# Gated cross-attention and ternary feed-forward: scores as 32-row by 64-column products, biases in packs, another order in the first and last row

### What does this kernel compute?

```python
def attention(h, ctx, mask):                # h = layernorm(x); 16 heads of 32
    q, k, v = h @ Wq.T + bq, ctx @ Wk.T + bk, ctx @ Wv.T + bv
    s = clip(q @ k.T / sqrt(32), -50, 50)   # per head, 512 x 64
    p = softmax(where(mask, s, -50))
    d = clip(residual_scale, 0, 0.3) * ((p @ v) @ Wo.T + bo)
    return layernorm(d) * ln_gamma + ln_beta

def bit_linear(x, w, b):
    x_dq = round to 255 levels, scale from the row's largest |x|
    w_dq = round(w / mean|w|) clipped to -1, 0, 1, times mean|w|
    return x_dq @ w_dq.T + b

x = x + tanh(g_xattn) * attention(layernorm(x), ctx, mask)
y = layernorm(x)
x = x + tanh(g_ffn) * bit_linear(silu(bit_linear(y, gate_w, gate_b)) * bit_linear(y, val_w, val_b), out_w, out_b)
```

### What does the change do?

A head's scores become products of 32 rows (one head's features) by 64 columns (one head's keys), written to either half of a bank's partitions. Heads are stored swapped in pairs in every second block of 128 (the loads of Wq, Wk and their biases do that, in five transfers each where there was one), so that eight products of two blocks fall on eight different places of the array; the key tile is no longer block-diagonal. Scores come in two steps of two blocks, with 13 down products between, and write other banks. Gate and val biases of columns 1024 to 2047 come from a second pack of 32-row products issued after the third column block; VectorE adds only the val bias of the last one. Where it fits, the pack starts the output projection's bias too. In the first row the output weight is loaded and summed in another order, with a hand-written order for its first two tiles. In the last row VectorE makes the hidden codes of earlier tiles, and the last down product is cut in two halves of columns.

```diff
+BO_ROW = 3 * GROUP
...
-            return (psA[1], psA[0], psO, psT)[j % 4] if row is FIRST + 1 else (psA[1], psG[0], psA[0], psG[1], psA[1], psG[0], psV[0], psG[1])[j]
+            first, later = (psA[1], psA[0], psO, psT) + tuple(bank[0:4]), (psA[1], psG[0], psG[1], psT, psA[1], psG[0], psG[1], psV[0])
+            return (first if row is FIRST + 1 else later)[j]
+        def query_bank(prev, m):
+            return (psA[1], psT if prev else psA[0])[m % 2]
...
         def biased_by_vector(t, n):
-            return t != 2 and n >= 2
+            return t != 2 and n == NCH - 1
+        def quant_by_vector(t, att, pre):
+            return not att or not pre and t == NT - 1
...
+            def swapped(dst, src, s):
+                two = dst.rearrange("p (r e) n -> p r e n", e=2), src.rearrange("p (r e) n -> p r e n", e=2)
+                sp.dma_start(two[0][:, :, 0, :], two[1][:, :, 0, :]).then_inc(s, 16)
+                for i in range(HPC):
+                    to, head = slice(HD * i, HD * (i + 1)), slice(HD * (i ^ 1), HD * ((i ^ 1) + 1))
+                    sp.dma_start(two[0][to, :, 1, :], two[1][head, :, 1, :]).then_inc(s, 16)
...
-                for i in range(HPC):
-                    e = i % 2
-                    head = slice(HD * i, HD * (i + 1))
-                    sp.dma_start(kcur[head, :, e * T:(e + 1) * T], keys[head, :, row, :]).then_inc(k_loaded.sem, 16)
+                sp.dma_start(kcur[:, :, :], keys[:, :, row, :]).then_inc(k_loaded.sem, 16)
...
+                    wait(sp, pv_done, 0, NT)
+                    load_w(2, 2)
+                    load_w(2, 3)
                     sp.wait_ge(s_wtr, 4)
                     load_w(2, 0)
...
                     sp.wait_ge(s_wtr, 6)
                     load_w(2, 1)
...
-                    sp.wait_ge(s_wtr, W_GROUPS)
-                    load_w(2, 2)
-                    sp.wait_ge(s_wtr, W_GROUPS + 4)
-                    load_w(2, 3)
...
                     for g, ps, w, done, used in ((0, psG[i % 2], wg, g_done, silu_done),
                                                  (1, psV[i % 2], wv, v_done, hid_ready)):
-                        if i >= 2:
+                        by_vector = g and biased_in_vector(t, i)
+                        begun = i < 2 or i == 3 and not by_vector
+                        if not begun:
                             wait(pe, used, b, m - 2)
-                        last_bias = i >= 2 and not (g and biased_by_vector(t, i))
                         for k in range(KC):
-                            ins = M.matmul(ps[:], xqT[:, t % 2, k, :], w[:, k, cols], start=(i >= 2 and k == 0),
-                                           stop=(k == KC - 1 and not last_bias))
-                        if last_bias:
-                            at = 2 * g + i - 1
-                            ins = M.matmul(ps[:], inv_rows[:, t % 2, :], bias_parts[:, at * CW:(at + 1) * CW],
-                                           start=False, stop=True)
-                        ins.then_inc(done.sem, 1)
+                            ins = M.matmul(ps[:], xqT[:, t % 2, k, :], w[:, k, cols], start=(not begun and k == 0),
+                                           stop=(k == KC - 1 and i != 2))
+                        if i != 2:
+                            ins.then_inc(done.sem, 1)
+                    if i == 2:
+                        more_biases(t)
...
+                def more_biases(t):
+                    def bias(r, ps, **marks):
+                        part = slice(GROUP * r, GROUP * (r + 1))
+                        return M.matmul(ps[:], inv_rows[part, t % 2, :], bias_parts[part, CW:2 * CW], **marks)
+                    wait(pe, silu_done, b, NCH * t + 2)
+                    if not biased_in_vector(t, NCH - 1):
+                        wait(pe, hid_ready, b, NCH * t + 2)
+                    elif bo_ahead(t):
+                        wait(pe, d_ready, a if t == NT - 1 else b, (2, 3, None, 1)[t])
+                    bias(0, psG[0], start=False, stop=True).then_inc(g_done.sem, 1)
+                    bias(1, psG[1], start=True, stop=False)
+                    bias(2, psV[0], start=False, stop=True).then_inc(v_done.sem, 1)
+                    if not biased_in_vector(t, NCH - 1):
+                        bias(3, psV[1], start=True, stop=False)
+                    elif bo_ahead(t):
+                        M.matmul(psA[0][:], ones_b16[BO_ROW:, :], bo[BO_ROW:, :], start=True, stop=False)
...
-                    if m >= 2:
-                        wait(pe, p_ready, a, 2 * m - 2)
+                        if b is FIRST:
+                            pe.wait_ge(s_up, 5)
+                        else:
+                            wait(pe, silu_done, b, 2 * NCH)
                     elif b is FIRST:
-                        if m == 1:
-                            pe.wait_ge(s_up, 5)
-                    elif m == 0:
-                        wait(pe, silu_done, b, NCH + 3)
+                        pe.wait_ge(s_free_dve, len(BY_VECTOR))
                     else:
-                        wait(pe, d_ready, b, 3)
-                        wait(pe, silu_done, b, 2 * NCH)
-                    if m == KC - 1 and b is not FIRST:
                         wait(pe, hid_ready, b, NCH + 3)
+                        wait(pe, p_ready, a, 3)
                     terms = ((0, 0), (0, 1), (1, 0))
                     for n, (k_part, q_part) in enumerate(terms):
-                        for h in range(2):
-                            pair = slice(h * P // 2, (h + 1) * P // 2)
-                            ins = M.matmul(score_bank(a, 2 * m + h)[:], kcur[pair, k_part * KC + m, :],
-                                           q_parts[pair, q_part, m, :], start=(n == 0), stop=(n == len(terms) - 1))
+                        for m in (2 * s, 2 * s + 1):
+                            for r in range(HPC):
+                                head, e = slice(HD * r, HD * (r + 1)), (r + m) % 2
+                                ins = M.matmul(score_bank(a, 2 * m + r // 2)[e * T:(e + 1) * T, :],
+                                               kcur[head, k_part * KC + m, :], q_parts[head, q_part, m, :],
+                                               start=(n == 0), stop=(n == len(terms) - 1))
...
+                def first_tile():
+                    gate_val(0, 0)
+                    pe.wait_ge(*copied(1, W_GROUPS - 2))
+                    weight_total(2)
+                    query(0)
...
                     if att and t == 1:
-                        for m in range(KC):
-                            scores(m)
-                            if finish and m in BETWEEN_SCORES:
-                                down(*last, BETWEEN_SCORES[m])
+                        for s in range(2):
+                            if finish and not s:
+                                down(*last, range(0, DOWN_AT_SCORES[0]))
+                            scores(s)
+                            if finish:
+                                down(*last, range(*DOWN_AT_SCORES[s:s + 2]))
...
+                    if ffn and quant_by_vector(t, att, pre) and not (end and t == NT - 1):
+                        quant(t)
...
-            for q in (0, 2, 1, 3):
-                pe.wait_ge(s_end_T[q // 2], q % 2 + 1)
-                for k in range(q * KC, (q + 1) * KC):
-                    ins = M.matmul(psA[0][:], hidT[(NT - 1) % 2][:, k, :], wo2[:, k, :], start=(k == 0),
-                                   stop=(k == FC - 1))
-            ins.then_inc(s_end_o, 1)
+            for h, (_, cols) in enumerate(END_PIECES[1:]):
+                for q in (0, 2, 1, 3):
+                    if h == 0:
+                        pe.wait_ge(s_end_T[q // 2], q % 2 + 1)
+                    for k in range(q * KC, (q + 1) * KC):
+                        ins = M.matmul(psA[h][:, cols], hidT[(NT - 1) % 2][:, k, :], wo2[:, k, cols], start=(k == 0),
+                                       stop=(k == FC - 1))
+                ins.then_inc(s_end_o, 1)
...
-BETWEEN_SCORES = {1: range(0, 10), 2: range(10, 16)}
+DOWN_AT_SCORES = (0, 13, 16)
```

More of the change, by code:

```diff
@@ L755, in body @@
                     if update:
-                        update_start(*ahead(b, t, 1))
+                        if not (att and t == 2):
+                            update_start(*ahead(b, t, 1))
+                        root(*ahead(b, t, 1), 0)
                     if pre:
@@ L777, in body @@
                         c_low(a, 3)
+                    if att and t == 1:
+                        update_start(b, t + 2)
                     if pre and t != 2:
@@ L990, in first_row, with second_tile @@
                     round_w(1, 2)
-                    sum_abs(2, 0)
+                    sum_abs(2, 3)
                     act.wait_ge(s_vd, 16)
                     wait(act, v_loaded, 0, 16 * 2)
-                    for g in range(0, W_GROUPS, 2):
-                        weight_copy(1, g)
+                    weight_copy(1, 0)
+                    weight_copy(1, 2)
```

(161 more changed lines are left out.)

184 lines of the change are left out of this document (82 added, 102 removed).

### What did one profiled run look like?

The page is one execution under the profiler, slowest core; times in us unless marked ns, Lnnn a source line. Parts: engine busy times, 40 slices in busy tenths (PEclk is TensorE's granted clock), DMA queues, the critical chain, the costliest instruction groups (busy, mean ns, idle before and its releaser), DMA issues.

```text
span 739.1 us, 13613 instructions
## 1 busy us (share of the span) xinstructions
PE 689.7 (93%) x4333; PEld 331.5 (45%) x4333; DVE 592.5 (80%) x1243; ACT 505.7 (68%) x668; POOL 311.6 (42%) x482
## 2 busy tenths in 40 slices
PE   4999657779999999999999999999999999999996
PEld 4435435344544354445444544444444444444443
DVE  6896698488787988888887888788878877778865
ACT  4485778689657866786578767786679656855563
POOL 4310315223654356435734474446534643354530
PEclk9999885999999999999999999999999999999999
DMA  8874525312653266335443544336433632263213
GB/s 330 246 243 151 118 90 155 102 31 56 129 132 71 70 126 127 77 85 114 107 106 85 112 101 114 85 85 128 100 74 75 149 71 56 52 129 83 56 43 72
DMA packets 170323, 80.09 MB, mean 108 GB/s; under 512 B 149496, under 2 KB 149788, under 8 KB 169647
## 3 DMA queue, kind: packets, MB, share of 16 engines
q1 hardware_dynamic: 170286, 79.64, 44.5%
HBM read 37.85 MB, written 10.56 MB: 66 GB/s over the span
## 4 chain that ended last, share of the span: by engine, by line
PE 77%; DVE 9%; ACT 5%; DMA 4%; issue 3%; POOL 0%; SPq 0%; DVEq 0%; ACTq 0%
PE psum L1747 26%; PE psum L1781 22%; PE psum L1772 13%; PE psum L1845 5%; PE psum L1824 3%; PE psum L1751 2%; DMA arena<-in_L_xattn_Wq 2%; DMA extra<-in_L_ffn_out_w 1%; PE psum L1739 1%; PE psum L2001 1%; ACT arena L913 1%; PE psum L1988 1%; PE psum L1759 1%; DVE hmax L1259 1%; PE psum L1700 1%
## 5 line engine op out<-in xcount | busy, mean ns | idle before, releaser
L1747 PE MATMUL psum<-ternary,xqT 128*128 128x512 f16 x1024 | 246.3, 381 | 1.5 <-ACT arena L873 1.5
L1747 PEld LDWEIGHTS psum<-ternary,xqT 128*128 128x128 f16 x1024 | 96.1, 98 | 119.3 <-issue 9.3
L1772 PE MATMUL psum<-ternary,arena 128*128 128x512 f16 x496 | 116.1, 379 | 2.9 <-DMA arena<-arena 2.9
L680 POOL TENSOR_TENSOR rstd<-var_e,minus_half 128x1 f32<-128x1 f32 x64 | 39.8, 622 | 182.4 <-DVE var_e L1297 92.4
L873 ACT ACTIVATE arena<-psum,dequant 128x512 f32<-128x512 f32 x128 | 86.2, 679 | 40.8 <-PE psum L1751 26.6
L881 ACT ACTIVATE arena<-arena,round_c,hscale 128x1024 f32<-128x1024 f32 x62 | 73.7, 1239 | 15.1 <-DVE hscale L1271 15.1
L1781 PE MATMUL psum<-wo_hi,arena 128*128 128x512 f16 x256 | 81.4, 379 | 0.0
L1259 DVE TENSOR_REDUCE hmax<-arena 128x1 f32<-128x1024 f32 x64 | 77.5, 1211 | 0.5
L1781 PE MATMUL psum<-arena,wq_hi 128*128 128x512 f16 x256 | 77.2, 383 | 0.2
L1254 DVE SCALAR_TENSOR_TENSOR arena<-psum,dequant,arena 128x512 f32<-128x512 f32 x80 | 59.5, 745 | 17.9 <-ACT arena L873 15.6
L1772 PEld LDWEIGHTS psum<-ternary,arena 128*128 128x128 f16 x496 | 45.8, 98 | 59.9 <-issue 10.5
(11 more groups left out here) (216 smaller groups left out, 1233.4 us busy)
## 6 DMA issues: line engine op xcount, KB each, us to landing
arena<-in_x SPq DMA_DIRECT2D x64, 256.0 KB, 2.8
out<-arena SPq DMA_DIRECT2D x31, 256.0 KB, 2.3
arena<-in_L_ffn_gate_w SPq DMA_DIRECT2D x4, 1024.0 KB, 12.9
arena<-in_L_ffn_out_w SPq DMA_DIRECT2D x3, 1024.0 KB, 4.9
ternary<-in_L_ffn_val_w SPq DMA_DIRECT2D x2, 1024.0 KB, 11.2
arena<-arena SPq DMA_TRANSPOSE x90, 3.1
ternary<-in_ctx SPq DMA_DIRECT2D x1, 1024.0 KB, 5.5
ternary<-in_L_xattn_Wk SPq DMA_DIRECT2D x1, 1024.0 KB, 8.0
```

The source lines that it names most:

```text
L1747: ins = M.matmul(ps[:], xqT[:, t % 2, k, :], w[:, k, cols], start=(i >= 2 and k == 0), stop=(k == KC - 1 and not last_bias))
L1772: ins = M.matmul(psO[:], hidT[t % 2][:, k, :], wo2[:, k, :], start=(k == 0), stop=(k == FC - 1))
```

### How fast was the old version?

| | us |
|---|---|
| median of three runs | 740.93 |
| the profiled execution's own time | 740.9 |
| span of its trace | 739.1 |
| TensorE busy | 689.7 (93%) |
| VectorE busy | 592.5 (80%) |
| ScalarE busy | 505.7 (68%) |
| GpSimd busy | 311.6 (42%) |
| mean granted TensorE clock | 0.974 |

### Faster or slower?

Change in run time: -2.4%.

The changed kernel takes 722.7 us (median of four runs, 721.18 to 723.76) where the kernel before takes 740.87 us: ratio 0.9758, 95% interval 0.9736 to 0.9780. Run again beside other kernels on another occasion it took 721.89 us, ratio 0.9743 (0.9708 to 0.9778). The profiled execution took 723.76 us, its span is 721.9 us against 739.1 us.

What follows compares the result with a forecast made beforehand. The prediction took TensorE to set the pace in the steady rows, busy 74.94 of 75 us. It summed 740.9 - 12.5 (rows) - 6 (first row) - 1.5 (last row) = 721 us, range 710 to 732 us.

Steps and rivals of the forecast that it cites:

- Scores: Score products in steady rows: eight 32-row products run at once instead of two 64-row ones, taking 1.0 us off a row.
- the limit on it: Score products: some 35 ns for each further product, by which 48 take 1.7 to 2.0 us a row.
- the six slots: Score products of a row: eight at once would need six slots of 0.22 us, 1.3 us.
- the way to a slower kernel: Products sharing 32 rows not side by side, switching adding as much: scores 5.2 us a row, 749 us; slower 0.05.
- Biases: Steady rows: thirteen bias products go, 2.8 us; four packs come, 1.7 us; net 1.1 us off a row.
- New waits: Steady rows: exponentials get less time before the next tile, scores wait for their tile's last silu; 0.3 us charged, a guess.
- First row: First row: output weights load after six transpose groups, not twelve; 6 us of their 10.80 us transfer wait comes off.
- Last row: Last row: codes on VectorE, and the halved last product letting part of its 3.47 us cover its tail; 1.5 us.
- Sum: Whole kernel: 12.5 us from about seven rows, 6 from the first row, 1.5 from the last, off 740.9 us.
- The 1.8 us a row: Steady rows: scores 1.0 us plus biases 1.1 us less 0.3 us of waits, over about seven rows 12.5 us.

### Why was the prediction right in its time and off in some of its terms?

What the rows of five kernels say (busy is the row times the busy share of the stretch from 325 to 400 us, idle the rest; the kernels with the scores or both parts put back also load Wq and Wk in one transfer each):

| kernel | row, us | TensorE busy | idle |
|---|---|---|---|
| before | 76.40 | 76.34 | 0.06 |
| changed | 74.53 | 74.00 | 0.53 |
| changed, scores as 64-row products | 75.75 | 75.25 | 0.50 |
| changed, biases as before | 75.74 | 74.92 | 0.82 |
| changed, both put back | 76.22 | 76.09 | 0.13 |

**The main cause is TensorE time taken off rows that TensorE paces.** It was busy 74.94 of 75 us before the change. The scores and biases together take 76.09 - 74.00 = 2.1 us of work off a row, new waits give 0.4 us of it back, and the row falls by 1.69 us; order and banks add 0.2 us. Before to after, six whole rows gained 10.6 of the 17.2 us by which the span fell. The 0.2 us fit one stretch of scores fewer in a row (two of 12 products in place of one of 12 and two of 6): a stretch costs some 0.1 us extra at each end, an estimate from starts that lie 0.31 us apart where the form changes and 0.22 us where it does not. That part was not tried by itself.

**Scores: side by side was right, the limit on it was not.** The prediction took 1.0 us off a row for eight 32-row by 64-column products at once, with issue at about 35 ns for each further product as the limit. Measured: 48 products in 1.58 us, where 24 of 64 rows took 2.8 to 2.9 us. With the old form put back alone, on top of whole loads of Wq and Wk, the kernel took 726.92 us in place of 719.93 us and the row grew by 1.22 us. Issue was not the limit. In the changed kernel's trace eight score products begin within 0.03 us (321.15 to 321.18 us), the next eight some 0.24 us later and the last eight 0.22 us after those. So a row's 48 fill the six slots that the prediction first counted, 1.3 us, and most of the rest is the change of form: the last wave of each step is followed by a down product after 0.33 us, not 0.22. The 0.32 us of a pack of four, from which the 35 ns were taken, is one slot and such a change: its four products begin within 0.02 us (334.55 to 334.57 us in the trace before).

Products that share 32 rows and differ in columns do run side by side, and the way to a slower kernel that the prediction named, products taking turns and 749 us, did not happen. The Trainium skill, TensorEngine Tiling (Array Packing), Tiling Modes, lists eight tiles of 32 rows by 64 columns; the trace agrees, with eight at once. The Trainium skill, TensorE: Matmul & The Clock Gate, Measured speedup vs the span model, adds about 4 ns for each further tile of a pack; the trace agrees, with eight starts in 0.03 us.

**Biases: about right in sum.** The prediction took 2.8 us of full-height products off and put 1.7 us of packs on, net 1.1 us. With the biases put back alone, TensorE's busy time per row rose by 0.9 us and the row by 1.21 us, and the kernel took 730.35 us (0.9878 of the kernel before, the changed kernel 0.9758). The difference is waiting, 0.82 us a row in place of 0.53: TensorE then waits 0.6 us a row for VectorE's normalised attention output (called delta in the kernel; 0.3 us in the changed kernel) and 0.2 us for the exponentials. That VectorE's three further bias additions a row are what delays it fits, but was not tried by itself.

**New waits: guessed at 0.3 us a row, measured 0.4 to 0.5.** They are others than those named. Not the exponentials and not the last silu, but the weighted values' wait for that same output of VectorE (0.3 us a row) and a layernorm output transposed by a transfer (0.15 us). The waits also make the two parts worth more together than one by one: from the kernel with both put back (76.22 us), scores alone (75.74) or biases alone (75.75) gain 0.5 us, both 1.69 us.

**First row: the step that failed.** The prediction said that 6 us comes off because the output weights arrive earlier. The wait for their sum did go, from 4.7 us to 1.1 us at the longest, and the first row from its scores to the next row's became 4.5 us shorter. What TensorE waited for from 76 to 172 us, in the kernel before and in the changed one (total, times, longest):

```profile
PE psum L1663 <- DVE wsum L1157: 5.8, 2, 4.7
```

```profile
PE psum L1946 <- DVE wo_lo L1662: 3.0, 1, 3.0
...
PE psum L1757 <- DVE wsum L1210: 1.1, 1, 1.1
```

The second step of the first row's scores (L1946) has a wait of 3.0 us of its own, for the low part of the output projection's weight on VectorE; what that wait costs was not tried. The larger miss lies ahead of it: the five-piece loads of Wq and Wk, read as part of the change and not priced, delay the set-up. The pass over Wq began at 18.6 us in place of 16.0, and with whole loads (which pair the heads wrongly in every second block, at the same work) it began at 16.14 us again. TensorE then restarted at a granted clock of 0.66 from 20 to 30 us in the profiled execution (1.00 before), and its first scores were 4.2 us late. By estimate, 0.66 over 10 us loses 3.4 us, and the kernel before lost 1.7 us at 0.88 and 0.89 from 45 to 60 us; the difference and the 2.5 us of the loads make up the 4.2 us. Net gain of the first row: 0.4 us in the profiled execution.

**Last row: mis-sized.** The prediction gave 1.5 us. With the last row's work put back alone, the time from the last scores to the end grew by 3.0 us (102.48 to 105.52 us) and the kernel took 724.78 us (0.9816 of the kernel before). The larger part is not the halved product (from its start to the end 6.3 us in place of 6.7): the last product starts 14.1 us after the last input's transposed codes are copied, and 15.9 us with the last row put back. In between lie the codes' move from ScalarE to VectorE and the last val bias on TensorE, which were not tried apart.

**Sum.** 12.5 + 6 + 1.5 = 20 us was forecast; 18.2 us was measured by the medians and 17.2 us between the two traces. In the traces the first row gave 0.4 us in place of 6, the six whole rows 10.6 us, 1.77 us each in place of 1.8, and the stretch from the last scores to the end 6.2 us in place of 3.3 (one row and the last row's 1.5). Of these 6.2 us, 3.0 us are the last row's own work, and 2.7 us went when scores and biases were both put back. The 1.8 us a row held partly by luck: the scores' gain was put 0.2 us too low and the biases' 0.2 us too high, the waits 0.1 to 0.2 us too low, and the order's 0.2 us was not forecast. So did the time: a first row 5.6 us too good stood against an end 2.9 us too poor.

### What carries over to other kernels?

Where one engine is busy in all of a repeated stretch, count its slots, price small products by how many run side by side, and add some 0.1 us for each change of form. The gain arrives less the new waits of that engine: here 1.69 of 2.1 us a row with both cuts, but only some 0.5 us with either alone, though the biases alone took 0.84 and the scores alone 1.17 us of work off. Two cuts on one engine can be worth more together than apart, so a single undo doesn't give shares that add up. Price what makes the better layout possible too: here eight more transfers at the start cost 2.5 us that the products had to earn back.

### What did the runs show of the hardware that was not expected?

A change of form on TensorE costs about 0.1 us at either end. In the kernel before, the first pack starts 0.31 us after the last full-height product (334.25 to 334.56 us), where full-height products follow each other after 0.22 us, and the next one starts 0.32 us after the pack. The 24 products of a score step start in waves of eight, 0.22 to 0.24 us apart, and the down product follows 0.33 us after the last wave.

Each transfer costs the issuing queue 0.43 to 0.82 us in these chains, half or an eighth of a weight about as much as a whole one (pieces 0.43 to 0.62 us, whole weights 0.45 to 0.51): eight more of them put Wq's last issue from 3.74 to 7.65 us, 3.9 us, of which 2.5 us reached the end of the load.

The same first key product took 3.70 us in the kernel before, 6.7 us in the changed kernel and 5.40 us in two variants (scores as 64-row products on whole loads; the last row as before); the mean granted clock from 20 to 30 us was 1.00, 0.66 and 0.83 in these. With whole loads alone it was 0.50, the lower of the two levels (1.2 GHz), from 20 to 25 us and 1.00 (2.4 GHz) again from 30 to 35 us. Just before this product TensorE had stood idle for 2.0 us in the kernel before (0.98 and 1.03), 3.6 us in the changed one (2.56 and 1.03), and 2.2 and 3.0 us in the two variants. The idle time alone does not settle it: with whole loads alone it was 2.35 us and the product took 6.66 us, and in the changed kernel measured again it was 3.5 us and the product took 5.16 us, at 0.83. The set-up differs by some microseconds between executions with the clock, so the gains of single parts are better read from the rows than from totals: undoing the scores alone gave 7.0 us in the medians and 7.9 us between the second and eighth scores of the two traces (455.61 against 447.71 us).
